# A mixture-of-experts kernel: the last image's five token tiles routed in one round instead of two

## What was changed

`ROUNDS` has four entries instead of five: tiles 15 to 19 (image 3) form one round. `TM`, the most tiles in a round, stays 5, and so do all buffers but `cum`, which has one slice of 8 numbers fewer. The steps `top2.4`, `shift.4`, `gate_exp.4`, `limits.4`, `weigh.4`, `rank.4` and `slots.4` are gone, and `rank.3` has products over five tiles (12 of them where rounds 3 and 4 had 8 and 6). The order lists of all engines are laid out anew, in every part of the attention stage; the steps in them are otherwise the same. No function's body is changed. Shown are the constant and the ends of the lists:

```diff
-ROUNDS = [(0, 5), (5, 10), (10, 15), (15, 18), (18, 20)]
+ROUNDS = [(0, 5), (5, 10), (10, 15), (15, 20)]
 ACT_BANKS = (1, 0, 0, 2)
 TM = max(g1 - g0 for g0, g1 in ROUNDS)
...
 PE_ORDER = """
...
-head_norm.3.3@7 mix.3.4@5 head_norm.3.4@4 attn_out.3.3@6 attn_out.3.4@7 xn2_turn.3.0@5 xn2_turn.3.1@4
-xn2_turn.3.2@6 router.3.0@7 router.3.1@5 router.3.2@4 xn2_turn.3.4@7 router.3.4@5 xn2_turn.3.3@6 rank.3@4
-router.3.3@7 rank.4@6 counts@4
+attn_out.3.2@7 head_norm.3.3@4 mix.3.4@5 head_norm.3.4@6 attn_out.3.3@7 attn_out.3.4@4 xn2_turn.3.1@5
+xn2_turn.3.0@6 xn2_turn.3.2@7 router.3.1@4 router.3.0@5 router.3.2@6 xn2_turn.3.3@4 xn2_turn.3.4@7 router.3.3@5
+router.3.4@6 rank.3@4 counts@7
...
 ACT_ORDER = """
...
-ln2_apply.3.0 ln2_apply.3.1 ln2_apply.3.2 xn2_turn.3.0 xn2_turn.3.1 ln2_rsqrt.3.1 xn2_turn.3.2 ln2_apply.3.4
-gate_exp.3 xn2_turn.3.4 ln2_apply.3.3 xn2_turn.3.3 gate_exp.4
+ln2_apply.3.2 xn2_turn.3.1 xn2_turn.3.0 ln2_rsqrt.3.1 xn2_turn.3.2 ln2_apply.3.3 ln2_apply.3.4 xn2_turn.3.3
+xn2_turn.3.4 gate_exp.3
...
 DVE_ORDER = """
...
-ln2_newton.3.0 og.3.4 attn_out.3.3 ln2_stats.3.3 attn_out.3.4 ln2_stats.3.4 router.3.0 router.3.1 ln2_newton.3.1
-router.3.2 shift.3 top2.3 weigh.3 limits.3 slots.3 router.3.3 router.3.4 top2.4 shift.4 limits.4 weigh.4 counts
-slots.4
+attn_out.3.3 ln2_stats.3.3 attn_out.3.4 ln2_stats.3.4 router.3.1 ln2_newton.3.1 router.3.0 router.3.2 router.3.3
+router.3.4 top2.3 shift.3 limits.3 weigh.3 slots.3 counts
...
 POOL_ORDER = """
...
-row_scatter.12 state.3.3 row_scatter.13 row_scatter.11 row_scatter.14 row_scatter.10 row_scatter.16
-row_scatter.17 row_scatter.15 row_scatter.18 row_scatter.19
+row_scatter.10 state.3.3 row_scatter.11 row_scatter.12 row_scatter.13 row_scatter.14 row_scatter.16
+row_scatter.17 row_scatter.18 row_scatter.19 row_scatter.15
```

More of the change, by code:

```diff
@@ L48 @@
 PE_ORDER = """
[L49 to L88, removed]
@@ L89 @@
-head_norm.3.3@7 mix.3.4@5 head_norm.3.4@4 attn_out.3.3@6 attn_out.3.4@7 xn2_turn.3.0@5 xn2_turn.3.1@4
-xn2_turn.3.2@6 router.3.0@7 router.3.1@5 router.3.2@4 xn2_turn.3.4@7 router.3.4@5 xn2_turn.3.3@6 rank.3@4
-router.3.3@7 rank.4@6 counts@4
+we_turn.0@4 we_turn.1@5 we_turn.2@6 we_turn.3@7 x_turn.0.0.1@4 x_turn.0.0.0@5 x_turn.0.1.0@0 x_turn.0.1.1@6
+g1_turn@7 embed.0.0@4 embed.0.1@5 x_turn.0.2.1@6 x_turn.0.2.0@7 g1_mul@4 x_turn.0.3.1@5 x_turn.0.3.0@1
+embed.0.2@6 xn_turn.0.1@7 xn_turn.0.4@4 embed.0.3@5 v_proj.0.1@6 xn_turn.0.0@7 v_proj.0.4@4 v_proj.0.0@5
@@ new lines @@
+x_turn.1.0.1@7 x_turn.1.0.0@4 xn_turn.0.2@6 x_turn.1.1.1@2 xn_turn.0.3@3 x_turn.1.1.0@0 q_proj.0.0.0@6
+gate_proj.0.1.0@1 decay_proj.0.0.1@4 k_proj.0.1.1@3 decay_proj.0.1.0@5 decay_proj.0.1.1@4 gate_proj.0.0.0@2
+q_proj.0.1.1@7 decay_proj.0.0.0@5 gate_proj.0.1.1@4 embed.1.0@1 v_proj.0.2@4 gate_proj.0.0.1@5 q_proj.0.1.0@4
+x_turn.1.2.1@0 v_proj.0.3@2 embed.1.1@1 range_sum.0@4 k_proj.0.0.0@7 q_proj.0.0.1@6 k_proj.0.1.0@5
+x_turn.1.3.1@4 k_proj.0.0.1@7 x_turn.1.2.0@6 x_turn.1.3.0@5 exact.0 k_turn.0.2@7 k_turn.0.1@3 k_turn.0.0@2
@@ new lines @@
+k_turn.0.3@4 state.0.0@6 scores.0.0 state.0.1@5 embed.1.2@6 scores.0.2 x_turn.2.0.1@7 state.0.2@4 x_turn.2.0.0@5
+mix.0.0@6 xn_turn.1.0@7 embed.1.3@5 scores.0.1 state.0.3@6 head_norm.0.0@4 mix.0.2@7 mix.0.1@5 xn_turn.1.3@4
+attn_out.0.0@0 head_norm.0.2@1 xn_turn.1.2@4 xn_turn.1.1@6 x_turn.2.1.1@2 xn_turn.1.4@3 embed.2.0@0
+head_norm.0.1@6 decay_proj.1.1.0@4 decay_proj.1.0.1@1 gate_proj.1.0.1@5 decay_proj.1.1.1@6 attn_out.0.2@7
+xn2_turn.0.0@4 k_proj.1.1.1@5 scores.0.3 gate_proj.1.1.0@6 q_proj.1.1.0@7 decay_proj.1.0.0@4 scores.0.4
@@ new lines @@
+attn_out.0.1@6 mix.0.3@4 x_turn.2.2.0@6 k_proj.1.0.1@0 v_proj.1.1@1 head_norm.0.3@2 mix.0.4@3 q_proj.1.0.0@7
+head_norm.0.4@6 gate_proj.1.0.0@5 v_proj.1.2@4 q_proj.1.0.1@1 range_sum.1@6 gate_proj.1.1.1@7 attn_out.0.3@4
+attn_out.0.4@5 xn2_turn.0.1@6 xn2_turn.0.2@7 v_proj.1.3@4 q_proj.1.1.1@2 v_proj.1.0@5 router.0.0@3
+x_turn.2.1.0@1 k_proj.1.1.0@0 x_turn.2.2.1@2 v_proj.1.4@3 k_proj.1.0.0@5 embed.2.1@4 exact.1 x_turn.2.3.1@5
+k_turn.1.0@6 router.0.2@7 scores.1.0 state.1.0@4 k_turn.1.1@6 k_turn.1.3@5 xn2_turn.0.3@7 xn2_turn.0.4@4
@@ new lines @@
+state.1.1@6 router.0.1@4 scores.1.1 k_turn.1.2@5 state.1.3@4 router.0.3@6 mix.1.0@7 xn_turn.2.1@5 scores.1.2
+head_norm.1.0@6 mix.1.1@7 xn_turn.2.0@5 state.1.2@6 head_norm.1.1@0 attn_out.1.0@1 mix.1.2@5 attn_out.1.1@6
+scores.1.3 router.0.4@7 x_turn.2.3.0@4 embed.2.2@6 mix.1.3@0 x_turn.3.0.0@4 x_turn.3.0.1@6 embed.2.3@5
+xn_turn.2.4@7 x_turn.3.1.1@6 v_proj.2.1@4 head_norm.1.2@5 v_proj.2.0@1 head_norm.1.3@6 rank.0@2 v_proj.2.4@5
+xn_turn.2.3@7 attn_out.1.2@3 xn_turn.2.2@1 x_turn.3.1.0@0 embed.3.0@5 decay_proj.2.1.0@7 decay_proj.2.1.1@6
@@ new lines @@
+gate_proj.2.1.1@4 x_turn.3.2.0@7 k_proj.2.1.0@6 q_proj.2.1.1@3 x_turn.3.2.1@1 xn2_turn.1.1@2 decay_proj.2.0.1@4
+attn_out.1.3@0 q_proj.2.0.1@5 embed.3.1@4 scores.1.4 decay_proj.2.0.0@7 gate_proj.2.1.0@6 q_proj.2.1.0@4
+mix.1.4@7 x_turn.3.3.0@4 x_turn.3.3.1@0 head_norm.1.4@1 router.1.1@7 gate_proj.2.0.1@2 k_proj.2.0.0@3
+gate_proj.2.0.0@1 attn_out.1.4@6 q_proj.2.0.0@7 embed.3.3@4 range_sum.2@6 k_proj.2.0.1@7 xn2_turn.1.0@5
+v_proj.2.2@6 k_proj.2.1.1@7 embed.3.2@5 router.1.0@6 exact.2 scores.2.0 k_turn.2.2@7 xn2_turn.1.2@4 k_turn.2.0@6
@@ new lines @@
+xn2_turn.1.3@5 router.1.2@4 router.1.3@5 state.2.0@6 k_turn.2.3@0 xn2_turn.1.4@1 k_turn.2.1@2 mix.2.0@3
+router.1.4@6 xn_turn.3.1@4 xn_turn.3.3@7 state.2.2@6 state.2.1@5 head_norm.2.0@1 xn_turn.3.0@2 v_proj.2.3@0
+rank.1@1 attn_out.2.0@5 xn_turn.3.4@3 v_proj.3.0@2 v_proj.3.1@4 xn_turn.3.2@0 v_proj.3.4@3 state.2.3@4
+scores.2.1 gate_proj.3.1.1@7 decay_proj.3.1.1@5 gate_proj.3.0.1@6 decay_proj.3.0.0@7 scores.2.2 mix.2.1@6
+decay_proj.3.1.0@7 scores.2.3 head_norm.2.1@5 decay_proj.3.0.1@7 gate_proj.3.1.0@6 mix.2.2@4 mix.2.3@7
@@ new lines @@
+scores.2.4 gate_proj.3.0.0@5 attn_out.2.1@4 head_norm.2.3@5 q_proj.3.1.1@0 mix.2.4@1 q_proj.3.1.0@5
+head_norm.2.2@7 v_proj.3.3@4 k_proj.3.1.1@6 attn_out.2.3@5 q_proj.3.0.0@7 attn_out.2.2@4 q_proj.3.0.1@6
+head_norm.2.4@5 k_proj.3.0.0@7 k_proj.3.0.1@4 k_proj.3.1.0@6 range_sum.3@5 attn_out.2.4@7 v_proj.3.2@2
+xn2_turn.2.2@6 xn2_turn.2.0@5 exact.3 scores.3.1 k_turn.3.2@4 router.2.0@7 xn2_turn.2.1@5 scores.3.0
+router.2.1@7 router.2.2@5 xn2_turn.2.4@6 xn2_turn.2.3@0 router.2.4@7 k_turn.3.1@6 k_turn.3.0@5 router.2.3@7
@@ L92 @@
+state.3.1@6 state.3.0@5 mix.3.0@7 scores.3.2 head_norm.3.0@4 mix.3.1@5 scores.3.3 head_norm.3.1@6 state.3.2@7
+k_turn.3.3@5 rank.2@4 attn_out.3.0@0 state.3.3@6 mix.3.2@5 attn_out.3.1@7 head_norm.3.2@4 scores.3.4 mix.3.3@6
+attn_out.3.2@7 head_norm.3.3@4 mix.3.4@5 head_norm.3.4@6 attn_out.3.3@7 attn_out.3.4@4 xn2_turn.3.1@5
+xn2_turn.3.0@6 xn2_turn.3.2@7 router.3.1@4 router.3.0@5 router.3.2@6 xn2_turn.3.3@4 xn2_turn.3.4@7 router.3.3@5
+router.3.4@6 rank.3@4 counts@7
 """
 ACT_ORDER = """
-we_turn.0 we_turn.1 we_turn.2 we_turn.3 x_turn.0.0.1 x_turn.0.0.0 x_turn.0.1.0 x_turn.0.1.1 g1_turn embed.0.0
@@ L96 @@
[L96 to L115, removed]
@@ L131 @@
-gate_exp.3 xn2_turn.3.4 ln2_apply.3.3 xn2_turn.3.3 gate_exp.4
+we_turn.0 we_turn.1 we_turn.2 we_turn.3 x_turn.0.0.1 x_turn.0.0.0 x_turn.0.1.1 x_turn.0.1.0 g1_turn embed.0.0
+w5_split.3 w5_split.4 w5_split.2 embed.0.1 x_turn.0.2.1 x_turn.0.2.0 ln1_rsqrt.0.0 g1_mul x_turn.0.3.1
+x_turn.0.3.0 ln1_apply.0.1 ln1_apply.0.4 w5_split.1 xn_turn.0.1 embed.0.2 xn_turn.0.4 ln1_apply.0.0 embed.0.3
+xn_turn.0.0 ln1_rsqrt.0.1 v_proj.0.4 v_proj.0.1 ln1_apply.0.2 ln1_apply.0.3 xn_turn.0.2 x_turn.1.0.0 xn_turn.0.3
@@ new lines @@
+x_turn.1.1.1 x_turn.1.1.0 gate_proj.0.1.0 v_proj.0.0 decay_proj.0.0.1 x_turn.1.0.1 decay_proj.0.1.0
+decay_proj.0.1.1 gate_proj.0.0.0 decay_log.0.1 gate_proj.0.1.1 decay_proj.0.0.0 decay_log.0.0 v_proj.0.2
+decay_exp.0.1 embed.1.0 decay_exp.0.0 v_proj.0.3 x_turn.1.2.1 gate_proj.0.0.1 gate_silu.0 x_turn.1.3.1 embed.1.1
+exact.0 x_turn.1.2.0 x_turn.1.3.0 k_turn.0.0 k_turn.0.1 ln1_rsqrt.1.0 state.0.0 scores.0.0 ln1_apply.1.4
+k_turn.0.2 k_turn.0.3 ln1_apply.1.1 state.0.1 embed.1.2 ln1_apply.1.0 x_turn.2.0.1 x_turn.2.0.0 mix.0.0
@@ new lines @@
+scores.0.2 xn_turn.1.0 state.0.2 embed.1.3 scores.0.1 ln1_rsqrt.1.1 head_norm.0.0 mix.0.2 ln1_apply.1.3
+ln1_apply.1.2 xn_turn.1.3 state.0.3 head_norm.0.2 x_turn.2.1.1 xn_turn.1.4 xn_turn.1.1 mix.0.1 xn_turn.1.2
+ln2_rsqrt.0.0 head_norm.0.1 decay_proj.1.1.0 decay_proj.1.0.1 ln2_apply.0.0 gate_proj.1.0.1 decay_proj.1.1.1
+embed.2.0 xn2_turn.0.0 decay_log.1.1 scores.0.3 gate_proj.1.1.0 decay_proj.1.0.0 decay_log.1.0 decay_exp.1.1
+mix.0.3 x_turn.2.2.0 v_proj.1.1 head_norm.0.3 mix.0.4 decay_exp.1.0 head_norm.0.4 ln2_rsqrt.0.1 v_proj.1.2
@@ new lines @@
+gate_proj.1.0.0 ln2_apply.0.2 ln2_apply.0.1 gate_proj.1.1.1 gate_silu.1 x_turn.2.1.0 v_proj.1.0 ln2_rsqrt.0.2
+v_proj.1.3 x_turn.2.2.1 ln2_apply.0.4 ln2_apply.0.3 xn2_turn.0.1 v_proj.1.4 xn2_turn.0.2 exact.1 embed.2.1
+x_turn.2.3.1 k_turn.1.0 ln1_rsqrt.2.0 state.1.0 k_turn.1.1 xn2_turn.0.4 k_turn.1.3 state.1.1 xn2_turn.0.3
```

(38 more changed lines are left out.)

78 lines of the change are left out of this document (41 added, 37 removed).

## The computation

```python
B, S, D, F, E = (4, 512, 256, 1024, 8)        # with txt: S becomes 544
h = jnp.concatenate([tok(x), txt], axis=1)
h = h + attn(_layernorm(h))
...
# ffn(_layernorm(h)), added to h:
T, K, cap = B * S, 2, ceil(T * K * 1.25 / E)
logits = jnp.clip(xf @ Wr, -CLAMP, CLAMP)
top_v, top_i = jax.lax.top_k(logits, K)
top_p = softmax of top_v
experts = top_i.reshape(T * K)
oh = experts[:, None] == jnp.arange(E)[None, :]
pos = jnp.sum(jnp.cumsum(oh.astype(jnp.int32), axis=0) * oh, axis=-1) - 1
kept = pos < cap
xe = jnp.zeros((E, cap + 1, D)).at[experts, where(kept, pos, cap)].set(xf[tokens])[:, :cap]
h = silu(einsum('ecd,edf->ecf', xe, W1)) * einsum('ecd,edf->ecf', xe, W3)
ye = jnp.einsum('ecf,efd->ecd', h, W2)
out = jnp.zeros((T, D)).at[tokens].add(wk[:, None] * yp)
```

## Where the time went without the edit

| what | value |
|---|---|
| time, median of 3 runs | 654.47 us (651.31 to 656.78) |
| the profiled execution's own time | 654.97 us |
| its span in the profile | 653.1 us |
| PE busy | 592.1 us (91%) |
| DVE busy | 383.1 us (59%) |
| ACT busy | 334.2 us (51%) |
| POOL busy | 306.4 us (47%) |
| granted TensorE clock, mean | 0.949 |
| chain that ended last, PE's share | 85% |

### Profiler output for the unedited kernel

One profiled execution on the slowest core, in us unless ns is written; L12 is line 12 of the kernel. 1 busy time (PEld: TensorE's weight loads), 2 busy tenths in 40 slices (PEclk: granted clock), 3 DMA queues, 4 the chain that ended last, 5 costly groups with the idle time before them and its releaser, 6 DMA issues.

```text
span 653.1 us, 14335 instructions
## 1 busy us (share of the span) xinstructions
PE 592.1 (91%) x5028; PEld 551.3 (84%) x5028; DVE 383.1 (59%) x992; ACT 334.2 (51%) x885; POOL 306.4 (47%) x370
## 2 busy tenths in 40 slices
...
GB/s 185 294 292 88 42 11 85 4 81 101 88 4 47 43 21 2 77 30 72 235 53 208 16 195 79 66 200 9 208 66 80 186 8 226 48 99 40 9 14 32
DMA packets 44486, 59.49 MB, mean 91 GB/s; under 512 B 5120, under 2 KB 33040, under 8 KB 44432
## 3 DMA queue, kind: packets, MB, share of 16 engines
...
## 4 chain that ended last, share of the span: by engine, by line
PE 85%; issue 4%; DVE 3%; another core or an unknown queue 2%; ACT 1%; POOL 1%; DMA 1%; SPq 1%; DVEq 0%; ACTq 0%; POOLq 0%
PE ps L1674 48%; PE ps L1723 13%; PE ps L1847 3%; PE ps L1902 3%; PE ps L1888 3%; PE ps L1718 2%; PE ps L1793 2%; PE ps L1883 2%; PE ps L1692 1%; PE ps L1895 1%; PE ps L1863 1%; PE ps L1917 1%; PE ps L1910 1%; PE ps L1810 1%
## 5 line engine op out<-in xcount | busy, mean ns | idle before, releaser
L1674 PE MATMUL ps<-sb_xe_hi,sb_rounded 128*128 128x320 f32 (+1 forms) x1024 | 212.1, 300 | 0.0
L1674 PEld LDWEIGHTS ps<-sb_xe_hi,sb_rounded 128*128 128x128 f32 x1024 | 167.4, 189 | 3.7 <-issue 2.8
L1674 PE MATMUL ps<-sb_xe_lo,sb_rounded 128*128 128x320 f32 (+1 forms) x512 | 151.5, 296 | 0.0
L1244 DVE TENSOR_TENSOR sb_dec<-ps,sb_gate 128x320 f32<-128x320 f32 (+1 forms) x128 | 58.7, 458 | 68.0 <-ACT sb_gate L996 57.3
L1674 PEld LDWEIGHTS ps<-sb_xe_lo,sb_rounded 128*128 128x128 f32 x512 | 97.4, 190 | 0.0
L1723 PE MATMUL ps<-sb_rounded,sb_h_hi 128*128 128x256 f32 x512 | 94.3, 285 | 0.0
L996 ACT ACTIVATE sb_gate<-ps 128x320 f32<-128x320 f32 (+1 forms) x128 | 52.1, 407 | 76.2 <-PE ps L1674 75.7
L1723 PEld LDWEIGHTS ps<-sb_rounded,sb_h_hi 128*128 128x128 f32 x512 | 78.3, 188 | 0.0
L853 POOL DMA_INDIRECT out_rows<-sb_att,sb_s_token x40 | 61.6, 1541 | 31.2 <-DVE sb_att L1263 23.9
L1723 PE MATMUL ps<-sb_rounded,sb_h_lo 128*128 128x256 f32 x256 | 71.9, 281 | 0.0
L1255 DVE TENSOR_TENSOR sb_h_lo<-sb_dec,sb_h_hi 128x256 fp32r<-128x256 f32 x128 | 70.9, 554 | 0.0
...
## 6 DMA issues: line engine op xcount, KB each, us to landing
...
```

The lines of the kernel that those rows point to most:

```text
L1244: made(dve.tensor_tensor(dec_flat[:, cols], ps[2 * half + 1][:, 0:width], gate_flat[:, cols], ALU.mult), "dve", s)
L1674: ins = pe.matmul(out_ap, lhs, rhs, start=(i == 0), stop=(i == n - 1))
```

## Forecast, written ahead of the run

TensorE was taken to set the end from the expert stage on, which waits for scattered and fetched token rows. First scatter 4.7 us later, less 0.2 for the new orders, gave 659.0 us, range 653.5 to 663.0.

## Measured

Run time stayed within half a per cent, up by 0.49%.

The changed kernel takes 658.37 us (median of 42 runs, 655.97 to 668.88); before, measured in as many runs beside it, takes 655.81 us. The ratio is 1.0049, with a 95% interval of 1.0033 to 1.0065: 3.2 us slower (2.2 to 4.3); the two medians alone would give 2.6 us. The forecast was 659.0 us, and slower.

A forecast was written before the change was run, and what follows sets the result against it.

The forecast's parts named there:

- What was said to bound the kernel: From 319 us TensorE sets the end, 320.87 us busy of 334; a later scatter moves the whole expert stage.
- about seventeen: Small VectorE operations that one round for image 3 removes, forecast as work that was hidden.
- The sum: End of image 3's routing: routers, marks, rank and slots added up; first scatter at about 300.2 against 295.43, 4.7 us later.
- the last routers would end earlier: Image 3's last two routers, without round 3 in between, should end at about 292.1 us instead of 294.7.
- five tiles' marks: Image 3's routing, after the last routers: 3.0 us as in image 2, so to 295.2 us.
- twelve rank products: Image 3's routing, after the marks: 2.9 us at clock 0.50, from 1.9 us for round 3's eight, to 298.2 us.
- the slots: Image 3's routing, after the rank: 1.1 to 1.2 us, to 299.4 us, the last step before the first scatter.
- 0.2 off for the new orders: Orders laid out anew elsewhere may give or take 1 to 2 us; 0.2 us was taken off.
- The strongest way to the other side: New orders close TensorE's waits before routing (9.8 us from 250 to 289) and outweigh the round: about 651 us; no separate chance.

## Afterwards

### Why the prediction was right, and where its sum was off

**What was said to bound the kernel holds.** The prediction said that TensorE sets the end from the expert stage on, so that a later fetch of the token rows moves the whole stage. The stage kept its length (320.98 us busy in 334, before 320.87). The fetch came 2.80 us later, the stage's first transpose 2.93 us later and the end 3.2 us later.

**The main cause is the start of the scatters.** With image 3 in one round, GpSimd can't scatter the first of its tiles until all five are routed. In two rounds, the second round's routing runs while the first three tiles are scattered: its slots were out at 299.70 us, before their first scatter at 303.09. From the third router's result to the first scatter it was 6.49 us before the change and 10.90 behind it, so 4.4 us more. With the new orders kept and only the two rounds put back it was 6.46 us, and in one series the kernel then took 0.9984 of the time before (0.9952 to 1.0016), where the changed one took 1.0070 (1.0036 to 1.0104). In the traces of these two whose third routers' results lie within 0.2 us (286.81 and 286.99), the span ends at 651.5 and 656.3 us. With the orders of before kept and only the round merged, the kernel took 1.0117 of before (1.0079 to 1.0156): the loss doesn't need the new orders. The operations that went away (23 of VectorE's instructions, where about seventeen were forecast, and 383.1 to 378.5 us of its work) were hidden: the second round's slots were out 3.4 us before their scatter was due.

**The steps of the sum.** The sum said that the last routers would end earlier once they no longer had to queue behind a rank; that five tiles' marks take 3.0 us, twelve rank products 2.9 us at the lower clock, and the slots 1.1 to 1.2 us; and that the first scatter would start 4.7 us later. Measured in the first trace: marks 2.70 (290.20 to 292.90), rank 2.79 (292.95 to 295.74), slots 1.16 (295.87 to 297.03), and the last two routers' results 2.98 us behind the third, where the sum had about 3.2. In all 4.4 us instead of 4.7. Two other traces with the same steps in this stretch, one of them of an execution of 665.5 us, have 3.7 us (10.23 and 10.16 us from the third router's result to the first scatter); there the last routers' results are out 2.30 and 2.24 us behind the third.

The rank's price was near because it was worked out from eight products in the same stretch, at the granted clock of 0.50 (1.2 GHz), and not taken from image 2's twelve at the full clock, which took 1.4 us (261.37 to 262.80; the prediction has 1.5). The Trainium skill, in "TensorE: Matmul & The Clock Gate", section "What's actually happening", gives 1.2 GHz for an idle array and 2.4 GHz for a busy one. The windows agree, with 0.50 from 289 to 312 us while TensorE works 3.69 of 23.

**What the sum lacked, and what is open.** 4.5 us was forecast and 3.2 measured. The sum had 4.7 us for the round and took 0.2 off for the new orders. It had no term for the order of the scatters. The changed kernel scatters a tile of 128 rows last, where before had the one of 32, and its fetch started 1.82 us behind the end of GpSimd's last scatter, against 1.42 before and 1.42 in the changed kernel with only its scatters in the tiles' own order: 0.4 us more.

The profiled pair differs by the same 3.2 us as the times, and that is in part luck. Its 4.4 and 0.4 us are set against a third router's result that came 2.0 us earlier (286.99 instead of 288.94), and those 2.0 us aren't a gain of the new orders that any run shows. Each image's attention has a branch, on a value worked out on the chip (`sb_exact_i`). At the first of the four the changed kernel is later. Before, and then now, with the total, number and longest of TensorE's waits for the input tiles in us:

```profile
52.52 0.14 DVE L1399 TENSOR_SCALAR sb_exact_i<-sb_exact_f 1x1 int32<-1x1 f32 x1
```

```profile
56.02 0.14 DVE L1398 TENSOR_SCALAR sb_exact_i<-sb_exact_f 1x1 int32<-1x1 f32 x1
...
PE ps L1792 <- DMA sb_x_in<-in_x: 3.4, 3, 2.1
```

The value came at 52.52 us before and at 56.02 now (51.9 to 52.5 us in three traces with the old orders, 54.3 to 57.9 in five with the new), and TensorE waited 3.4 us in all for loads of the input tiles, where the trace of before shows no such wait up to there. At the last branch it was still 2.7 us behind (237.77 against 235.07). Behind that branch TensorE stood idle for 0.90 us where before it had 4.28, and from the branch to the third router's result it took 49.2 us instead of 53.9. But the short gap isn't bound to the new orders: a kernel with the old orders up to there had it too (0.99 us), and took 49.4. The new orders reach the first branch later in every trace; what they win elsewhere, and whether they make the short gap more likely, wasn't separated.

The times show no net gain of theirs. With the new orders and two rounds, two series gave 1.0025 and 0.9984 of the time before, and old orders with only the last two tiles' steps in the changed kernel's order gave 1.0078 beside its 1.0070. The third router's result also moves from trace to trace with the same orders ahead of it: 288.94, 292.33 and 282.19 us with the old ones, 286.99, 284.66, 288.02, 286.81 and 294.12 with the new. So what part of the missing 1.3 us is a smaller price of the round, what part a small gain of the orders and what part chance can't be told at this size. The interval of the first result (2.2 to 4.3 us) ends just below 4.5, and that of a second series (1.0070, 1.0036 to 1.0104) has it inside.

**One thing in the orders was worth something, for the one-round kernel only.** The tile of 128 rows and the tile of 32 are normalised back to back. With only these steps changed in a one-round kernel of otherwise old orders, the last router's result is out 3.17 us behind the third instead of 4.36, and the first scatter 11.10 us behind it instead of 12.29: 1.2 us. Part of that can be the clock, as the same order of these steps gave 2.24 to 2.98 us in three traces of the changed kernel's orders. The times of the two (1.0078 and 1.0117 of before, in different series) don't contradict it, and can't show it.

**The strongest way to the other side** was that new orders close waits in attention and win more than the round costs, for 651 us. They did not: for that the same orders with two rounds would have to take about 0.988 of the time of before, and both series' intervals lie above 0.995.
